# The first two layer norms of each pair of sequences, formed by VectorE in place of ScalarE

## The chip, the cores and the metric

One core of a Trainium2 chip runs the whole kernel. The metric is the device time of one launch in microseconds; the kernel before takes 338.97 us (median of 3 runs, 338.55 to 339.49).

## The reference

The input x holds 32 sequences of 112 tokens with 256 features. A decoder layer with pre-norm is computed in three parts, each fed by a layer norm without weights and added to x:

```python
def _layernorm(x, axis=-1, eps=1e-05):
    m = jnp.mean(x, axis=axis, keepdims=True)
    v = jnp.var(x, axis=axis, keepdims=True)
    return (x - m) / jnp.sqrt(v + eps)

x = x + self_attention(_layernorm(x), w_q, w_k, w_v)              # rotary, causal, one softmax over D=256
x = x + cross_attention(ctx, ctx, _layernorm(x), Wk, Wv, Wq, Wo)  # ctx: 32 x 375 x 256
x = x + top1_of_8_experts(_layernorm(x), router_w, expert_w)      # weighted by the router's probability
```

The norm of part one is called h1 in the kernel, that of part two h2, that of part three h3.

## The kernel before

The 32 sequences are worked on as 16 pairs (G = 2 sequences to a pair, one after the other in the free dimension, 112 tokens on the partitions). A software pipeline runs over steps s = -3 to 17. In step s the engines do the cross attention of pair s, the self attention scores and values of pair s + 1, the first norm, transposes and query and key products of pair s + 2, the statistics of pair s + 3, and the router of pairs s - 1 and s - 2. Five steps are written out at the start and six at the end, and those between are a hardware loop of two steps a turn. After the steps, 35 tiles of 128 rows each go through their expert.

The order of work on each engine is the order in its `step` function; engines meet through semaphores alone. What matters here:

- A norm of pair p runs in four stations. VectorE takes `bn_stats` per sequence (L731, `norm_sums`) and `bn_aggr` (L739, `norm_means`), which leaves mean and variance in `mv`. The Pool engine (`powers`, L1051 to L1062) forms `ve` = variance + eps (L1056), `nmean` = -mean (L1057), `rs` = ve to the power -1/2 (L1059) and `nm` = rs * nmean (L1061), on 112 x 2 numbers each. ScalarE (`norm`, L599 to L605) forms h = rs * x + nm with one ACTIVATE of 112x256 per sequence (L603). TensorE transposes h through the identity.
- n = 0 is h1 (source xs), n = 1 is h2 (source x1), n = 2 is h3 (source row). For n = 2, rstd and shift lie in the row itself, as the rows are scattered to memory and normed a second time, after the experts are chosen, in `tile_norm`.
- ScalarE's step begins with the norm h1 of pair s + 2 (L639). Near its end come the copy of h3T, the norm h2 of pair s + 1 (L702), then `zT_high` of pair s, the copy of the cross attention's result out of PSUM (L706), and `h2T_high` (L713).
- VectorE's step: `cross_residual` (L809), `first_min` (L772), `router_norm` (L731), `route_rows`, `norm_means` for n = 2, `route_row`, ..., `first_residual` x1 (L786), `cross_sum`, `cross_norm` (L731), `norm_means` for n = 1, `rotate` (L762, L763: tq and tk), `first_norm` of pair s + 3 (L731), `zT_low` (L750), router work and `h2T_low`.
- Pool's step: `powers` for n = 2; `scatter` of pair s - 2 (two indirect DMAs, L1094); `h1T_sum` (L1124); `powers` for n = 1; `rotated` (L1069: two adds of 128x224 for qr, two for kr); `powers` for n = 0; `with_bias` (L1077: two adds of 112x256 for x1b).
- TensorE ends its step with `cross_z` (L427), `router_logits` (L456), `cross_transposes` of h2 (L391) and `cross_out` (L340 with wvo and zT), which waits for `zT_low`. The next step begins with `first_scores` (L369), which waits for qr and kr.

Of the kernel before, what the change touches and what calls it, by code (L numbers as in the profile page):

```python
# [21 lines left out]
G = 2  # L22
# [44 lines left out]
def build(nc, x, ctxs, consts, w_self, w_fold, b_fold, w_router, w_expert, b_expert, out):  # L67
    with ExitStack() as stack:
        def sb(name, shape, dt=F32):
            return stack.enter_context(nc.sbuf_tensor(name, shape, dt))  # L70
# [88 lines left out]
        nmean = [sb(f"nmean{n}", [T, G]) for n in range(3)]  # L159
        rs = {(n, k): sb(f"rs{n}{k}", [T, G]) for n in range(2) for k in range(2)}  # L160
        nm = {(n, k): sb(f"nm{n}{k}", [T, G]) for n in range(2) for k in range(2)}
        for k in range(2):
            rs[2, k], nm[2, k] = row[:, k, :, C_RSTD], row[:, k, :, C_SHIFT]
# [63 lines left out]
        (a_self, a_h1, a_h1T, a_v, a_p1, a_pT, a_h2, a_h2T, a_qt, a_xp, a_xpT, a_z, a_h3, a_h3T, a_er, a_fold,  # L227
         a_eh, a_ehT) = (sem(n) for n in (
            "a_self a_h1 a_h1T a_v a_p1 a_pT a_h2 a_h2T a_qt a_xp a_xpT a_z a_h3 a_h3T a_er a_fold "
            "a_eh a_ehT").split())  # L230

        (d_self, d_fold, d_h1T, d_h2T, d_z, d_tq, d_tk, d_min1, d_ri1, d_x1, d_minx, d_rix, d_x2, d_lg, d_mxr, d_dif, d_w,
         d_key, d_idx, d_oh, d_rk2, d_posf, d_base, d_bvo, d_row, d_tab, d_ey, d_eo) = (sem(n) for n in (
            "d_self d_fold d_h1T d_h2T d_z d_tq d_tk d_min1 d_ri1 d_x1 d_minx d_rix d_x2 d_lg d_mxr d_dif d_w "
# [9 lines left out]
        g_pow = [sem(f"g_pow{n}") for n in range(3)]  # L244
# [81 lines left out]
        def _(pe):  # L326
            def first_transposes(p):
                wait(pe, a_h1, p + 1)
                wait(pe, a_qt, (p - 1) * HALF)
                for c in range(HALF):  # L330
                    for g in range(G):
                        m = pe.transpose(ps_T[:, c, g], h1[:, g, c::2], ident[0:T, 0:T])
                m.then_inc(pe_h1T, 1)
# [259 lines left out]
        def _(act):  # L593
# [5 lines left out]
            def norm(p, n, slot, dst, src, done, used):  # L599
                wait(act, g_rs[n], p + 1)  # L600
                wait(act, used, p)
                for g in range(G):
                    a = act.activation(dst[:, g], src(g), ACT.Identity, bias=nm[n, slot][:, g:g + 1],  # L603
                                       scale=rs[n, slot][:, g:g + 1])
                a.then_inc(done, 1)  # L605
# [30 lines left out]
            def step(s, k, half):  # L636
                p = s + 2
                if live(p):
                    norm(p, 0, k, h1, lambda g: xs[:, k, g], a_h1, pe_h1T)  # L639
# [40 lines left out]
                for g in range(G):  # L680
                    if live(s):
                        wait(act, d_minx, s * G + g + 1)
                        wait(act, pe_xpT, (s - 1) * G + g + 1)
                        if g == 0:
                            wait(act, d_rix, s)
                        act.activation(xp[:, g, 0:S], ps_xs[g], ACT.Exp, bias=mnx[:, g:g + 1], scale=-1.0,
                                       accum_out=sumx[:, g:g + 1]).then_inc(a_xp, 1)
                    p = s - 1
                    if g == 0 and live(p):
                        norm(p, 2, 1 - k, h3, lambda g: row[:, 1 - k, g, 0:D], a_h3, pe_h3T)  # L690
# [10 lines left out]
                if live(p):  # L701
                    norm(p, 1, 1 - k, h2, lambda g: x1[:, 1 - k, g], a_h2, pe_h2T)  # L702
# [25 lines left out]
        def _(dve):  # L728
# [51 lines left out]
            def first_residual(p, slot):  # L780
# [3 lines left out]
                wait(dve, a_h2, p - 1)  # L784
# [172 lines left out]
            def step(s, k, half):  # L957
# [83 lines left out]
        def _(pool):  # L1041
# [178 lines left out]
```

## Time and profile before

| | |
|---|---|
| median of 3 runs | 338.97 us |
| span of the profiled execution, first to last instruction | 334.8 us |
| PE, PEld busy | 297.3 us (89%), 259.4 us (77%) |
| DVE, ACT, POOL busy | 230.2 us (69%), 195.8 us (58%), 219.6 us (66%) |
| mean granted clock of TensorE | 0.979 |
| PE busy from 56 to 248 us, of each 16 us | 15.7 to 16.0 us |

The span leaves out what lies around the first and the last instruction; against the median of the runs that is 4.1 us. The time of the profiled execution itself is not shown apart from its span, so 338.97 us stands for it. A busy share is a mean over the whole span; the stages differ: about 40 us of start, twelve to thirteen steps of some 15.3 us in which TensorE hardly pauses, and a last stage with the experts. PE is the matmul queue and PEld the weight load that overlaps it. The profile joins the names h1, h2 and h3 to h, and x1 to x.

### The profile page before, as it was taken

What the parts mean: (1) busy time and instruction counts of PE and PEld (TensorE: products, weight loads), DVE (VectorE), ACT (ScalarE), POOL (GpSimd) and SP (SyncE); (2) the same over time, 40 slices, a digit from 0 to 9 for tenths busy, and PEclk for the clock granted to TensorE, in tenths of its full rate; (3) what the DMA queues carried; (4) which work ended last, traced back from release to release, by engine and by line L of the source; (5) the groups of instructions that cost most, each with busy time, mean ns of one, the idle gap of its engine ahead of it and who ended that gap; (6) DMA issues with size and microseconds to landing.
All of it is one profiled execution on the core that took longest, in us unless ns stands there. A gap on an engine that the chain in (4) does not pass through costs nothing.

```text
span 334.8 us, 8196 instructions
## 1 busy us (share of the span) xinstructions
PE 297.3 (89%) x2174; PEld 259.4 (77%) x2175; DVE 230.2 (69%) x837; ACT 195.8 (58%) x556; POOL 219.6 (66%) x414
## 2 busy tenths in 40 slices
PE   0679999999999999999999999999999879698960
PEld 0667879898989889898989898898978657576750
DVE  2446758686878777686868787776775658777770
ACT  2145566748575666667485756666664548276630
POOL 2339466686957777686968677786934427677772
PEclk9999999999999999999999999999999989899995
DMA  7606793443525151533425251515230045466620
GB/s 263 276 1 215 243 421 108 166 135 124 189 79 200 55 186 55 186 80 161 147 108 199 78 190 55 189 56 188 71 146 28 30 111 159 131 198 208 204 89 16
DMA packets 15862, 48.08 MB, mean 144 GB/s; under 512 B 2535, under 2 KB 10855, under 8 KB 13408
## 3 DMA queue, kind: packets, MB, share of 16 engines
q1 hardware_dynamic: 12192, 38.47, 33.3%
q0 software_dynamic: 3504, 8.96, 8.1%
q10 hardware_dynamic: 144, 0.39, 0.3%
q8 instruction: 9, 0.15, 0.2%
q14 instruction: 13, 0.11, 0.1%
HBM read 38.86 MB, written 9.38 MB: 144 GB/s over the span
## 4 chain that ended last, share of the span: by engine, by line
PE 31%; POOL 21%; issue 19%; DVE 15%; ACT 5%; DMA 4%; POOLq 1%; DVEq 1%; SPq 1%; ACTq 0%
PE bank L340 10%; PE bank L503 7%; POOL routed_rows L1094 5%; POOL rs L1059 3%; POOL h1T_sum L1124 3%; PE bank L411 3%; ACT h L603 3%; DVE st L731 3%; POOL row L1059 3%; PE bank L369 2%; POOL nmean L1057 2%; POOL ve L1056 2%; DVE zT_low L750 2%; PE bank L494 2%; DVE row L809 2%
## 5 line engine op out<-in xcount | busy, mean ns | idle before, releaser
L411 PE MATMUL bank<-cx,qt 128*112 128x375 f32 x128 | 45.6, 479 | 0.0
L427 PE MATMUL bank<-xpT,cx 128*128 128x112 f32 x384 | 45.5, 275 | 0.0
L1094 POOL DMA_INDIRECT routed_rows<-row,pos x32 | 32.2, 1005 | 20.1 <-POOL pos L1088 14.2
L1056 POOL TENSOR_SCALAR ve<-mv 112x2 f32<-112x2 f32 x48 | 10.8, 226 | 51.6 <-DVE mv L739 49.4
L427 PEld LDWEIGHTS bank<-xpT,cx 128*128 128x128 f32 x384 | 44.1, 192 | 0.0
L1109 POOL DMA_INDIRECT out<-eo,eid x35 | 34.9, 998 | 12.0 <-issue 7.0
L503 PE MATMUL bank<-wexp,ehT 128*128 x140 | 38.9, 404 | 0.4 <-ACT ehT L629 0.3
L603 ACT ACTIVATE h<-xs,nm,rs 112x256 f32<-112x256 f32 x32 | 17.5, 594 | 25.7 <-POOL nm L1061 25.7
L603 ACT ACTIVATE h<-x,nm,rs 112x256 f32<-112x256 f32 x32 | 17.5, 593 | 25.0 <-POOL nm L1061 25.0
L503 PEld LDWEIGHTS bank<-wexp,ehT 128*128 128x128 f32 x140 | 25.5, 203 | 3.7 <-issue 1.2
L411 PEld LDWEIGHTS bank<-cx,qt 128*112 128x112 f32 x128 | 20.6, 180 | 9.4 <-ACT qt L658 0.3
L797 DVE TENSOR_REDUCE mnx<-bank 112x1 f32<-112x375 f32 x32 | 17.6, 549 | 15.1 <-PE bank L411 13.6
L620 ACT ACTIVATE eh<-er_rows 128x256 f32<-128x256 f32 x35 | 20.7, 595 | 9.3 <-DMA er_rows<-routed_rows 9.0
L1124 POOL TENSOR_TENSOR h1T_sum<-h1T_high,h1T_low 128x448 f32<-128x448 f32 x16 | 18.5, 1156 | 11.7 <-DVE h1T_low L750 11.5
L1059 POOL TENSOR_TENSOR rs<-ve,mhalf 112x2 f32<-112x2 f32 x32 | 22.9, 715 | 2.7
L1077 POOL TENSOR_TENSOR x1b<-x,bvo 112x256 f32<-112x256 f32 x32 | 22.7, 731 | 0.0
L340 PE MATMUL bank<-h1T_high,wqk_self_high 128*128 128x224 f32 x64 | 20.4, 320 | 1.5 <-DVE h1T_low L750 1.4
L340 PE MATMUL bank<-wvo_high,zT_high 128*112 128x256 f32 x64 | 19.4, 303 | 2.6 <-DVE zT_low L750 2.3
L1069 POOL TENSOR_TENSOR qr<-tq 128x224 f32<-128x224 f32 x32 | 20.4, 654 | 1.8 <-DVE tq L763 1.8
L494 PE MATMUL bank<-cst,eh 128*128 128x128 f32 x70 | 14.8, 295 | 7.5 <-DVE ey L940 3.9
L1069 POOL TENSOR_TENSOR kr<-tk 128x224 f32<-128x224 f32 x32 | 20.4, 656 | 0.0
L494 PEld LDWEIGHTS bank<-cst,eh 128*128 128x128 f32 x70 | 9.7, 150 | 12.8 <-issue 4.7
(154 smaller groups left out, 925.2 us busy)
## 6 DMA issues: line engine op xcount, KB each, us to landing
cx<-in_ctxs SPq DMA_DIRECT2D x16, 1518.0 KB, 6.4
er_rows<-routed_rows SPq DMA_DIRECT2D x35, 130.0 KB, 2.2
xs<-in_x SPq DMA_DIRECT2D x16, 224.0 KB, 2.6
wexp<-in_w_expert SPq DMA_DIRECT2D x1, 2048.0 KB, 7.7
routed_rows<-padt POOLq DMA_DIRECT2D x2, 520.0 KB, 5.6
wfold<-in_w_fold SPq DMA_DIRECT2D x1, 1024.0 KB, 7.9
bexp<-in_b_expert SPq DMA_DIRECT2D x1, 1024.0 KB, 10.1
cst<-in_consts SPq DMA_DIRECT2D x1, 724.0 KB, 5.5
```

The source lines that it names most:

```text
L340: m = pe.matmul(ps, a[x], b[y], start=(n == 0 and i == 0), stop=(n == len(pairs) - 1 and i == 2))
L411: m = pe.matmul(ps_xs[g], qt[:, c, g], cx[:, slot, g, NAT + c * S:NAT + (c + 1) * S], start=(c == 0), stop=(c == HALF - 1))
L427: m = pe.matmul(ps_z[c][:, g], cx[:, slot, g, n * D + c * P:n * D + (c + 1) * P], xpT[:, g, n], start=(n == 0), stop=(n == ST - 1))
L494: m = pe.transpose(ps_tile[k][:, c * P:(c + 1) * P], eh[:, k, c * P:(c + 1) * P], ident)
L503: m = pe.matmul(ps_tile[k][:, D:2 * D], ehT[:, k, c], wexp[:, bass.ds(starts[k] + c * D, D)], start=(c == 0), stop=(c == HALF - 1))
L603: a = act.activation(dst[:, g], src(g), ACT.Identity, bias=nm[n, slot][:, g:g + 1], scale=rs[n, slot][:, g:g + 1])
L1059: pool.tensor_tensor(rs[n, slot][:, :], ve[n][:, :], mhalf[0:T, :], ALU.pow).then_inc(g_pow[n], 1)
L1069: a = pool.tensor_tensor(dst[:, c].rearrange("p g t -> p (g t)"), t[:, 0, c], t[:, 1, 1 - c], ALU.add)
L1077: a = pool.tensor_tensor(x1b[:, slot, g], x1[:, slot, g], bvo[:, :], ALU.add)
L1094: pool.indirect_dma_start(out=scratch, out_offset=bass.IndirectOffsetOnAxis(ap=pos[:, slot, g:g + 1].bitcast(U32), axis=0), in_=row[:, slo ...
L1109: pool.indirect_dma_start(out=out_rows, out_offset=bass.IndirectOffsetOnAxis(ap=eid[:, k:k + 1], axis=0), in_=eo[:, k], in_offset=None, bo ...
L1124: pool.tensor_tensor(h1T_sum[:, :, :, :], h1T[0][:, :, :, :].bitcast(F32), h1T[1][:, :, :, :].bitcast(F32), ALU.add).then_inc(g_h1T, 1)
```

## The change

The norms h1 and h2 go from ScalarE to VectorE, as (x - mean) * rstd in one `tensor_scalar` of two operations with two per-partition operands. With that, Pool's `nmean` and `nm` go for n = 0 and 1, and `powers` signals behind `rs`. For n = 2 all four small operations stay, `nmean` under a semaphore of its own. On VectorE h1 of pair s + 2 stands behind `first_min` and ahead of `router_norm`, and h2 of pair s + 1 behind `rotate` and ahead of `first_norm`. The wait of `first_residual` for the end of h2 on ScalarE goes, as both are on VectorE now. The semaphores a_h1 and a_h2 become d_h1 and d_h2.

```diff
@@ tensor
             def first_transposes(p):
-                wait(pe, a_h1, p + 1)
+                wait(pe, d_h1, p + 1)
...
             def cross_transposes(p):
-                wait(pe, a_h2, p + 1)
+                wait(pe, d_h2, p + 1)
@@ scalar, step
-                    norm(p, 0, k, h1, lambda g: xs[:, k, g], a_h1, pe_h1T)
...
-                    norm(p, 1, 1 - k, h2, lambda g: x1[:, 1 - k, g], a_h2, pe_h2T)
@@ vector
+            def normed(p, n, slot, dst, src, done, used):
+                wait(dve, g_rs[n], p + 1)
+                wait(dve, used, p)
+                for g in range(G):
+                    a = dve.tensor_scalar(dst[:, g], src(g), mv[n][:, g, 0:1], rs[n, slot][:, g:g + 1],
+                                          ALU.subtract, ALU.mult)
+                a.then_inc(done, 1)
...
             def first_residual(p, slot):
...
-                wait(dve, a_h2, p - 1)
@@ vector, step
                 if live(s + 1):
                     first_min(s + 1)
+                if live(s + 2):
+                    normed(s + 2, 0, k, h1, lambda g: xs[:, k, g], d_h1, pe_h1T)
                 if live(s - 1):
                     router_norm(s - 1, 1 - k)
...
                     rotate(s + 2)
+                if live(s + 1):
+                    normed(s + 1, 1, 1 - k, h2, lambda g: x1[:, 1 - k, g], d_h2, pe_h2T)
                 if live(s + 3):
                     first_norm(s + 3, 1 - k, (half + k) * 16 + 32)
@@ gpsimd, powers
                 if n < 2:
-                    wait(pool, (a_h1, a_h2)[n], p - 1)
+                    wait(pool, (d_h1, d_h2)[n], p - 1)
                 pool.sem_inc(g_gate)
-                pool.tensor_scalar(ve[n][:, :], mv[n][:, :, 1], EPS, None, ALU.add)
-                pool.tensor_scalar(nmean[n][:, :], mv[n][:, :, 0], -1.0, None, ALU.mult).then_inc(g_ve[n], 1)
+                pool.tensor_scalar(ve[n][:, :], mv[n][:, :, 1], EPS, None, ALU.add).then_inc(g_ve[n], 1)
+                if n == 2:
+                    pool.tensor_scalar(nmean2[:, :], mv[n][:, :, 0], -1.0, None, ALU.mult).then_inc(g_nmean, 1)
                 pool.wait_ge(g_ve[n], p + 1)
-                pool.tensor_tensor(rs[n, slot][:, :], ve[n][:, :], mhalf[0:T, :], ALU.pow).then_inc(g_pow[n], 1)
-                pool.wait_ge(g_pow[n], p + 1)
-                pool.tensor_tensor(nm[n, slot][:, :], rs[n, slot][:, :], nmean[n][:, :], ALU.mult
-                                   ).then_inc(g_rs[n], 1)
+                if n < 2:
+                    pool.tensor_tensor(rs[n, slot][:, :], ve[n][:, :], mhalf[0:T, :], ALU.pow).then_inc(g_rs[n], 1)
+                else:
+                    pool.tensor_tensor(rs[n, slot][:, :], ve[n][:, :], mhalf[0:T, :], ALU.pow).then_inc(g_pow, 1)
+                    pool.wait_ge(g_nmean, p + 1)
+                    pool.wait_ge(g_pow, p + 1)
+                    pool.tensor_tensor(nm2[slot], rs[n, slot][:, :], nmean2[:, :], ALU.mult).then_inc(g_rs[n], 1)
```

## Rows read from the trace of the kernel before

**Rows 1.** The page, part 1: busy time and share of each engine.
```profile
PE 297.3 (89%) x2174; PEld 259.4 (77%) x2175; DVE 230.2 (69%) x837; ACT 195.8 (58%) x556; POOL 219.6 (66%) x414
```

**Rows 2.** A stage: PE, PEld, DVE, ACT, POOL busy; granted clock, DMA, GB/s.
```profile
168.00:184.00 16.00, 15.94 (x130) 14.37 (x129) 12.00 (x46) 10.76 (x36) 11.91 (x24) 1.00 0.40 143
```

**Rows 3.** Chain of waits, 149 to 182 us: start us, us, what.
```profile
178.85 0.46 ACT h L603
...
180.04 0.36 DVE zT_low L750
```

**Rows 4.** Timeline of PE, PEld: start us, us, instruction, [idle before, releaser].
```profile
43.11 0.37 PE L340 MATMUL bank<-wvo_high,zT_high 128*112 128x256 f32 x1 [0.36 <-DVE zT_low L750]
...
180.44 0.17 PEld L340 LDWEIGHTS bank<-wvo_high,zT_high 128*112 128x112 f32 x1 [0.27 <-DVE zT_low L750]
...
180.45 0.37 PE L340 MATMUL bank<-wvo_high,zT_high 128*112 128x256 f32 x1
...
226.41 0.37 PE L340 MATMUL bank<-wvo_high,zT_high 128*112 128x256 f32 x1 [0.23 <-DVE zT_low L750]
```

**Rows 5.** Timeline of DVE, 168 to 182 us.
```profile
168.82 0.75 DVE L731 BATCH_NORM_STATS2 st<-row 112x6 f32<-112x256 f32 x2
...
178.46 0.74 DVE L731 BATCH_NORM_STATS2 st<-xs 112x6 f32<-112x256 f32 x2
...
179.70 0.69 DVE L750 TENSOR_TENSOR zT_low<-bank,zT_high 128x224 fp32r<-128x224 f32 x2 [0.51 <-ACT zT_high L610]
```

**Rows 6.** Timeline of POOL, 168 to 182 us.
```profile
170.35 0.22 POOL L1056 TENSOR_SCALAR ve<-mv 112x2 f32<-112x2 f32 x1 [1.79 <-DVE mv L739]
...
176.71 0.23 POOL L1056 TENSOR_SCALAR ve<-mv 112x2 f32<-112x2 f32 x1
...
177.00 0.23 POOL L1057 TENSOR_SCALAR nmean<-mv 112x2 f32<-112x2 f32 x1
...
177.31 0.72 POOL L1059 TENSOR_TENSOR rs<-ve,mhalf 112x2 f32<-112x2 f32 x1
...
178.27 1.27 POOL L1069 TENSOR_TENSOR qr<-tq 128x224 f32<-128x224 f32 x2
```

**Rows 7.** Timeline of ACT, 168 to 182 us.
```profile
178.34 1.09 ACT L603 ACTIVATE h<-x,nm,rs 112x256 f32<-112x256 f32 x2 [1.19 <-POOL nm L1061]
...
179.34 0.58 ACT L610 ACTIVATE zT_high<-bank 128x224 fp32r<-128x224 f32 x2
```

**Rows 8.** DVE by line and shape: busy us, mean ns, idle before.
```profile
L786 DVE SCALAR_TENSOR_TENSOR x<-bank,ri,xs 112x256 f32<-112x256 f32 x32 | 14.0, 480 | 5.2 <-PE bank L383 5.2
...
L899 DVE TENSOR_SCALAR tab_row<-off,w 1x24 int32<-1x24 f32 x1 | 0.2, 225 | 0.1
...
L950 DVE CAST up<-cst 112x112 bf16<-112x112 f32 x1 | 0.2, 219 | 0.8 <-DMA cst<-in_consts 0.8
...
L902 DVE TENSOR_SCALAR exc<-ex 1x24 f32<-1x24 f32 x1 | 0.2, 165 | 0.0
...
L955 DVE COPY base<-cst 112x8 f32<-112x8 f32 x1 | 0.2, 161 | 0.0
```

**Rows 9.** Timelines, 240 to 245 us; then L834: ns min/median/max, first, last start.
```profile
241.86 0.79 DVE L830 TENSOR_TENSOR dif<-lg,mxr 112x16 f32<-112x16 f32 x1
...
242.69 0.65 DVE L834 SCALAR_TENSOR_TENSOR key<-dif,cst 112x16 f32<-112x16 f32 x1
...
241.89 1.42 POOL L1077 TENSOR_TENSOR x1b<-x,bvo 112x256 f32<-112x256 f32 x2
...
L834 DVE SCALAR_TENSOR_TENSOR key<-dif,cst x16: 174/174/653, 58.4 to 281.4; 112x16 f32<-112x16 f32 x16
```

**Rows 10.** Timelines of DVE, then ACT, in the first 58 us.
```profile
7.89 0.41 DVE L1024 TENSOR_TENSOR wqk_self_low<-wself,wqk_self_high 128x256 fp32r<-128x256 f32 x1
...
8.39 1.09 ACT L603 ACTIVATE h<-xs,nm,rs 112x256 f32<-112x256 f32 x2 [2.60 <-POOL nm L1061]
...
20.11 0.37 ACT L665 ACTIVATE p<-sm,mn 112x112 f32<-112x112 f32 x1
```

More of the change, by code:

```diff
@@ L158, in build @@
         ve = [sb(f"ve{n}", [T, G]) for n in range(3)]
-        nmean = [sb(f"nmean{n}", [T, G]) for n in range(3)]
+        nmean2 = sb("nmean2", [T, G])
         rs = {(n, k): sb(f"rs{n}{k}", [T, G]) for n in range(2) for k in range(2)}
-        nm = {(n, k): sb(f"nm{n}{k}", [T, G]) for n in range(2) for k in range(2)}
+        nm2 = [row[:, k, :, C_SHIFT] for k in range(2)]
         for k in range(2):
-            rs[2, k], nm[2, k] = row[:, k, :, C_RSTD], row[:, k, :, C_SHIFT]
+            rs[2, k] = row[:, k, :, C_RSTD]
         big = sb("big", [1, E, FULL])
@@ L225, in build @@
             "pe_lg pe_rank pe_fold pe_eT pe_ey").split())
-        (a_self, a_h1, a_h1T, a_v, a_p1, a_pT, a_h2, a_h2T, a_qt, a_xp, a_xpT, a_z, a_h3, a_h3T, a_er, a_fold,
+        (a_self, a_h1T, a_v, a_p1, a_pT, a_h2T, a_qt, a_xp, a_xpT, a_z, a_h3, a_h3T, a_er, a_fold,
          a_eh, a_ehT) = (sem(n) for n in (
-            "a_self a_h1 a_h1T a_v a_p1 a_pT a_h2 a_h2T a_qt a_xp a_xpT a_z a_h3 a_h3T a_er a_fold "
+            "a_self a_h1T a_v a_p1 a_pT a_h2T a_qt a_xp a_xpT a_z a_h3 a_h3T a_er a_fold "
             "a_eh a_ehT").split())
-        (d_self, d_fold, d_h1T, d_h2T, d_z, d_tq, d_tk, d_min1, d_ri1, d_x1, d_minx, d_rix, d_x2, d_lg, d_mxr, d_dif, d_w,
+        (d_self, d_fold, d_h1, d_h2, d_h1T, d_h2T, d_z, d_tq, d_tk, d_min1, d_ri1, d_x1, d_minx, d_rix, d_x2, d_lg, d_mxr, d_dif, d_w,
          d_key, d_idx, d_oh, d_rk2, d_posf, d_base, d_bvo, d_row, d_tab, d_ey, d_eo) = (sem(n) for n in (
-            "d_self d_fold d_h1T d_h2T d_z d_tq d_tk d_min1 d_ri1 d_x1 d_minx d_rix d_x2 d_lg d_mxr d_dif d_w "
+            "d_self d_fold d_h1 d_h2 d_h1T d_h2T d_z d_tq d_tk d_min1 d_ri1 d_x1 d_minx d_rix d_x2 d_lg d_mxr d_dif d_w "
             "d_key d_idx d_oh d_rk2 d_posf d_base d_bvo d_row d_tab d_ey d_eo").split())
@@ L243, in build @@
         g_ve = [sem(f"g_ve{n}") for n in range(3)]
-        g_pow = [sem(f"g_pow{n}") for n in range(3)]
+        g_pow, g_nmean = sem("g_pow"), sem("g_nmean")
         g_rs = [sem(f"g_rs{n}") for n in range(3)]
@@ L597, in _, with norm @@
             act.activation(wqk_self[0][:, 1], wself[:, 1], ACT.Copy).then_inc(a_self, 1)
-            def norm(p, n, slot, dst, src, done, used):
+            def norm(p, n, by, dst, src, done, used):
                 wait(act, g_rs[n], p + 1)
@@ L602, in norm @@
                 for g in range(G):
-                    a = act.activation(dst[:, g], src(g), ACT.Identity, bias=nm[n, slot][:, g:g + 1],
-                                       scale=rs[n, slot][:, g:g + 1])
+                    a = act.activation(dst[:, g], src(g), ACT.Identity, bias=by(g)[0], scale=by(g)[1])
                 a.then_inc(done, 1)
@@ L636, in step @@
             def step(s, k, half):
-                p = s + 2
-                if live(p):
-                    norm(p, 0, k, h1, lambda g: xs[:, k, g], a_h1, pe_h1T)
                 p = s - 2
@@ L689, in step @@
                     if g == 0 and live(p):
-                        norm(p, 2, 1 - k, h3, lambda g: row[:, 1 - k, g, 0:D], a_h3, pe_h3T)
+                        norm(p, 2, lambda g: (nm2[1 - k][:, g:g + 1], rs[2, 1 - k][:, g:g + 1]), h3, lambda g: row[:, 1 - k, g, 0:D], a_h3, pe_h3T)
                 p = s
@@ L700, in step @@
                 p = s + 1
-                if live(p):
-                    norm(p, 1, 1 - k, h2, lambda g: x1[:, 1 - k, g], a_h2, pe_h2T)
                 p = s
@@ L735, in norm_means @@
                 dve.wait_ge(d_st[n], p + 1)
-                wait(dve, g_ve[n], p)
+                wait(dve, g_nmean if n == 2 else g_ve[n], p)
                 dve.sem_inc(d_gate)
```

## The prediction

> **What bounds the kernel now.** I read the page first for the busy shares, then the stages, and then the chain of waits with the timelines of all engines in one step. TensorE is busy 89% of the span and VectorE (DVE) 69% [rows 1]. In a stage of the middle TensorE is busy 15.94 of 16 us at a granted clock of 1.00, so taking work from ScalarE gains nothing by itself [rows 2]. What can be gained or lost is the small gap in which TensorE does wait, and the chain of waits shows where: h of ScalarE, then DVE's second zT_low at 180.04 us [rows 3]. The cross output at 180.45 us starts behind it, and its weight load had idled 0.27 us [rows 4]. So TensorE has some 0.3 us a step to give back, and everything beyond the end of zT_low pushes the step out one for one. The thirteen steps from pair 0, whose cross output starts at 43.11 us, to pair 12 at 226.41 us are alike, 183.3 / 12 = 15.3 us apart [rows 4]. I cost one of them and multiply by 13.
>
> The reader should see three tracks in the step that ends at 180.45 us. DVE is through with rotate at 178.46 us and starts the statistics of the next x (0.74 us for two). It then waits 0.51 us for zT_high and runs two zT_low from 179.70 to 180.39 us [rows 5]. Pool's ve for h2 starts at 176.71, rs at 177.31, and its adds for qr, two in 1.27 us, at 178.27 us [rows 6]. ScalarE starts h2 at 178.34 us, takes 1.09 us for two, and has zT_high queued behind it [rows 7].
>
> **The change part by part.**
>
> *ScalarE loses h1 and h2*, 2 x 1.09 us a step [rows 7]. In the steady step this brings only one thing: zT_high no longer stands behind h2, so DVE's wait of 0.51 us goes [rows 5]. DVE itself is what is late next.
>
> *DVE gains four tensor_scalar of 112x256.* None of this size is in the trace. Upper end: a DVE instruction of this shape with a per-partition operand took 480 ns, and two in a row cost the queue some 0.80 us (I take 0.08 us of overlap for each, as two bn_stats show) [rows 5, 8]. Lower end: the CAST of 112 numbers from SBUF to SBUF took 219 ns against 161 for the COPY of 8, or 0.56 ns a number, so 161 + 248 x 0.56 = 300 ns; the operand read per partition adds some 60 ns (225 against 165) [rows 8]. I take 360 ns, as CAST and COPY also have one source in SBUF: 0.28 us of queue each, 0.56 us for a pair of them.
>
> *h1 on DVE* stands ahead of the statistics of row, and so ahead of Pool's ve at 170.35 us, before which Pool sat idle 1.79 us for just this [rows 6]. All that Pool does from there to the end of the step is one run of work, its two scatters among it, so it comes 0.56 us later. Ahead of first_transposes h1 itself has cover: DVE is at it from 168.82 us [rows 5].
>
> *Pool loses nmean and nm.* nmean stood between ve and rs: 177.31 - 177.00 = 0.31 us [rows 6]. So ve for h2 starts at 176.71 + 0.56 = 177.27, rs at 177.57, and rs ends at 178.29 us; with nm gone the first qr add starts at about 178.25 us, as before. The halves cancel on this queue.
>
> *h2 on DVE* needs rs (178.29 us) and its own turn (178.46 us). Without anything else it would issue until 178.46 + 0.56 = 179.02, the statistics until 179.02 + 0.66 = 179.68, and zT_low end at 180.37 us against 180.39: no change to speak of [rows 5].
>
> *But both engines then want SBUF at once*, and this is the term that decides. At 241.86 us DVE started dif, an instruction on 16 numbers with both inputs in SBUF, beside Pool's two x1b adds. It took 0.79 us, to 242.65; the next, key, took 0.65 us, to 243.34, where it otherwise takes 174 ns. The two x1b adds took 1.42 us from 241.89, so each ended about when one DVE instruction did [rows 9]. So an instruction of DVE that reads through two ports stands still for a whole Pool add, one per instruction. If a tensor_scalar at 0.56 ns a number reads through both ports as well, it meets the four adds for qr and kr, which follow rs on Pool directly. The first add runs from 178.25 to about 178.90 us (1.27 / 2) and DVE's first h2 waits for it from 178.46, then runs 0.17 us to 179.07. The second add was next in line, 0.62 us to 179.69, and the second h2 ends at 179.86 us. Statistics from 179.78 to 180.44, zT_low to 181.13 us: 0.74 us later than 180.39 a step. That TensorE's gap was already open there is no help, as the cross output starts behind zT_low.
>
> The Trainium skill, page "SBUF — State Buffer", section "SBUF: two separate sides", states this as a rule: a DVE op in a 2-port mode, or with two inputs in SBUF, and a GpSimd op take a shared port pair by an exclusive lock, and the loser waits for the whole instruction of the other. Dif and key agree with the half on two inputs. By the rule the sum is the one with the 0.74 us; if it held for two inputs alone, it would be the one without.
>
> *The start* gains. The first h1 began on ScalarE at 8.39 and ended at 9.48 us, with TensorE waiting for it. DVE is free at 7.89 + 0.41 - 0.08 = 8.22 us and done with two at 8.86: -0.6 us. The second h1 held up p on ScalarE until 20.11 us; without it I estimate another -0.6 us [rows 10]. Together -1.2 us.
>
> *The end.* From pair 13 on Pool reaches its adds with less load, and h2 of the last pair meets the x1b adds instead. DVE has waits of its own there that cover it, and I cost it at nothing; without that cover it would be 0.74 us each for two steps, +1.5.
>
> **The sum.** 13 x 0.74 - 1.2 = +8.4 us. On the span of 334.8 us that is 343.2, and with the 4.1 us around it, by the median of the runs, 338.97 + 8.4 = 347.4 us. Bounds of the step: nothing at all at the lower end, and a gain of up to 0.1 us if a tensor_scalar costs less than I take; at the upper end each h2 loses a further turn, 2 x 0.62 us more.
>
> **The rivals.**
> 1. *No lock against one-source instructions.* The step stays as computed, -0.02 us, or -0.1 us with a tensor_scalar at 300 ns: 338.97 - 1.2 - (0.3 to 2) = 335.8 to 337.5 us, say 337, faster. One mechanism on the other side: zT_high leaves ScalarE's queue early and DVE fits h2 into the 0.51 us it waited. It decides below a pair cost of about 0.56 us. For it: all other DVE instructions of this size have one input in PSUM or are bn_stats, and none is seen blocked. Against it: 0.56 ns a number is twice the rate of the others, which one port hardly gives.
> 2. *One lock, not two.* DVE keeps its turn once it has the port: h2 waits 0.44 us for the first add and passes with both: +0.2 us a step, 13 x 0.2 - 1.2 = +1.4, 340.4 us. Against it: key waited anew after dif.
> 3. *The tensor_scalar runs at the rate of the others*, 0.80 us a pair, one port, no lock. Pool is 0.80 - 0.30 later than now, rs ends at 178.53, h2 starts at 178.58, zT_low ends at 180.73: +0.34 us, 13 x 0.34 - 1 = +3.4, 342.4 us.
> 4. *More than two turns lost*, or Pool's scatter held up by DVE too: up to 0.74 + 0.62 us a step, 355 us.
>
> **How the numbers follow.** Forecast (two turns lost) 0.48, its own range 344.5 to 350; rival 1 0.19; rival 2 0.13; rival 3 0.11; rival 4 0.09. About 0.3% (1 us) is what a measurement of this kernel can tell from no change. Faster by more than that: rival 1, 0.19. Within: the edges of rivals 1 and 2, 0.07. Slower: 0.74. The range takes in the forecast, rivals 2 and 3, and most of rival 1: 336.8 to 350.5 us.
>
> **What would show it.** In the changed profile: tensor_scalar of h2 (x1 as source) at 0.36 us if free, and stretched to 0.6 us and more if locked, ending with Pool's qr and kr adds; that of h1 (xs) at 0.36 us, as Pool is idle then. ve for h3 0.56 us later behind the cross output. zT_high on ScalarE without h ahead of it, and DVE no longer idle before zT_low. The weight load of the cross output idle for 0.9 to 1.0 us in place of 0.27, the steps 16.0 us apart. The prediction is wrong if h2 shows 0.36 us each beside running adds, or if the second h2 is not blocked, or if TensorE's gap doesn't follow zT_low.

## The result and the profile after

The kernel after takes 347.76 us (median of 4 runs, 346.82 to 350.31), the one before 338.92 (338.55 to 339.49) on the same chip. The ratio is 1.0267, with a 95% interval of 1.0222 to 1.0312: slower by 8.8 us. Times are medians of all runs of a kernel, and ratios compare its fast runs alone, as some runs, at a lower granted clock, are over 1.5% longer than the fastest of the same kernel. The profiled execution took 346.82 us for a span of 345.0.

The page of the kernel after, the span and the busy shares ([rows 1] of before):

```profile
span 345.0 us, 8134 instructions
PE 298.8 (87%) x2174; PEld 260.5 (76%) x2175; DVE 259.7 (75%) x901; ACT 166.5 (48%) x492; POOL 206.9 (60%) x350
```

ScalarE has given up its norms, as meant, and nothing is gained by that. The same stage as in [rows 2], from 168 to 184 us, read from the busy time of each engine in that window:

```profile
168.00:184.00 16.00, 15.32 (x124) 13.66 (x122) 13.38 (x48) 8.27 (x26) 10.70 (x20) 1.00 0.38 126
```

TensorE is busy 15.32 us of 16 where it was 15.94, at the same granted clock of 1.00: it waits more. The waits of the weight loads say for what (us in all, times, longest); the first row is of the kernel before:

```profile
PEld bank L340 <- DVE zT_low L750: 5.8, 16, 0.6
...
PEld bank L340 <- DVE zT_low L752: 11.9, 16, 0.9
...
PEld bank L391 <- DVE h L740: 4.1, 5, 1.7
```

6.1 us of the growth is ahead of the cross output, behind zT_low. Another 2.6 us stands ahead of the transposes of h2, which wait for h2 itself (4.1 us, where they waited 1.5 us for ScalarE's h before); 1.7 us of it is one wait, for the h2 of pair 14. The timeline of TensorE and its weight loads gives the steps ([rows 4] of before):

```profile
43.53 0.37 PE L340 MATMUL bank<-wvo_high,zT_high 128*112 128x256 f32 x1 [0.65 <-DVE zT_low L752]
...
170.91 0.17 PEld L340 LDWEIGHTS bank<-wvo_high,zT_high 128*112 128x112 f32 x1 [0.86 <-DVE zT_low L752]
...
234.44 0.37 PE L340 MATMUL bank<-wvo_high,zT_high 128*112 128x256 f32 x1 [0.56 <-DVE zT_low L752]
```

In the steady step the gap is 0.86 us, where it was 0.27 and 0.37 us in turn. The starts of this instruction cut both spans into stretches:

| stretch (start of the cross output) | before, us | after, us | difference |
|---|---|---|---|
| start of the span to pair 0 | 43.11 | 43.53 | +0.42 |
| pair 0 to pair 12 | 183.30 | 190.91 | +7.61 |
| pair 12 to pair 15 | 42.39 | 44.98 | +2.59 |
| pair 15 to the end of the span | 66.0 | 65.6 | -0.4 |
| span | 334.8 | 345.0 | +10.2 |

Twelve steps of 15.27 us became twelve of 15.91. In both kernels the cross output starts 0.05 us behind the end of the second zT_low, and rotate ends some 13.3 us behind the cross output before it. What grew is the piece between: from the end of rotate to the end of zT_low it took 1.85 and 1.95 us in turn, and takes 2.50 and 2.64. What stretches it is in VectorE's and Pool's timelines of one step ([rows 5, 6] of before). VectorE:

```profile
168.19 1.42 DVE L740 TENSOR_SCALAR h<-x,mv,rs 112x256 f32<-112x256 f32 x2
169.53 0.74 DVE L725 BATCH_NORM_STATS2 st<-xs 112x6 f32<-112x256 f32 x2
170.19 0.66 DVE L752 TENSOR_TENSOR zT_low<-bank,zT_high 128x224 fp32r<-128x224 f32 x2
...
174.51 0.73 DVE L740 TENSOR_SCALAR h<-xs,mv,rs 112x256 f32<-112x256 f32 x2
```

Pool:

```profile
167.12 0.23 POOL L1061 TENSOR_SCALAR ve<-mv 112x2 f32<-112x2 f32 x1
167.43 0.72 POOL L1066 TENSOR_TENSOR rs<-ve,mhalf 112x2 f32<-112x2 f32 x1
168.14 1.32 POOL L1078 TENSOR_TENSOR qr<-tq 128x224 f32<-128x224 f32 x2
169.42 1.33 POOL L1078 TENSOR_TENSOR kr<-tk 128x224 f32<-128x224 f32 x2
```

The same instruction, on operands of the same size, takes 0.73 us for the two of h1 (174.51), while Pool has nothing to do, and 1.42 us for the two of h2 (168.19), while Pool runs qr. The two h2 end at 169.61 us, 0.15 us behind the end of qr's second add (168.14 + 1.32 = 169.46). VectorE doesn't wait for zT_high any more; the line of zT_low has no idle in front.

All instructions of the new line, by their source (smallest, median and largest ns, first and last start in us):

```profile
L740 DVE TENSOR_SCALAR h<-xs,mv,rs x32: 402/408/826, 8.6 to 238.2; 112x256 f32<-112x256 f32 x32
L740 DVE TENSOR_SCALAR h<-x,mv,rs x32: 525/743/2283, 26.3 to 265.7; 112x256 f32<-112x256 f32 x32
```

h1 takes 408 ns and is seldom disturbed; h2 takes 743 ns in the median, and none of its 32 gets by with 408. By the trace, 31 of the 32 end 148 to 156 ns behind the end of an add of Pool, and one 208 ns.

### The profile page after: what moved, and what is told of

The parts are those of the page before. It is cut to its first block, busy times and chain, and to the rows that moved or that the text cites. A ratio compares the mean times of both kernels' runs of the same rounds, so it can differ in the third digit from the quotient of the medians.

```text
span 345.0 us, 8134 instructions
## 1 busy us (share of the span) xinstructions
PE 298.8 (87%) x2174; PEld 260.5 (76%) x2175; DVE 259.7 (75%) x901; ACT 166.5 (48%) x492; POOL 206.9 (60%) x350
## 4 chain that ended last, share of the span: by engine, by line
PE 48%; DVE 29%; issue 10%; DMA 4%; POOL 3%; ACT 1%; DVEq 1%; SPq 1%; POOLq 1%; ACTq 0%
PE bank L340 14%; PE bank L411 10%; PE bank L503 7%; DVE st L725 6%; DVE h L740 5%; PE bank L383 4%; PE bank L358 4%; DVE x L787 3%; PE bank L369 3%; DVE tq L765 2%; PE bank L332 2%; DVE tk L764 2%; DVE tk L765 2%; DVE zT_low L752 2%; DMA cst<-in_consts 2%
## 5 line engine op out<-in xcount | busy, mean ns | idle before, releaser
L503 PE MATMUL bank<-wexp,ehT 128*128 x140 | 38.2, 398 | 0.9 <-ACT ehT L628 0.7
L654 ACT ACTIVATE qt<-bank,bqk 128x224 f32<-128x224 f32 x32 | 14.3, 447 | 44.4 <-PE bank L340 44.4
L503 PEld LDWEIGHTS bank<-wexp,ehT 128*128 128x128 f32 x140 | 24.8, 197 | 4.2 <-issue 1.6
L609 ACT ACTIVATE zT_high<-bank 128x224 fp32r<-128x224 f32 x32 | 11.4, 358 | 29.2 <-PE bank L427 29.2
L740 DVE TENSOR_SCALAR h<-x,mv,rs 112x256 f32<-112x256 f32 x32 | 23.3, 767 | 1.4 <-POOL rs L1066 1.3
L1078 POOL TENSOR_TENSOR kr<-tk 128x224 f32<-128x224 f32 x32 | 21.2, 682 | 0.0
L494 PE MATMUL bank<-cst,eh 128*128 128x128 f32 x70 | 14.0, 283 | 7.7 <-DVE ey L941 4.7
## 6 DMA issues: line engine op xcount, KB each, us to landing
bexp<-in_b_expert SPq DMA_DIRECT2D x1, 1024.0 KB, 10.2
```

The source lines that it names most:

```text
L503: m = pe.matmul(ps_tile[k][:, D:2 * D], ehT[:, k, c], wexp[:, bass.ds(starts[k] + c * D, D)], start=(c == 0), stop=(c == HALF - 1))
L740: a = dve.tensor_scalar(dst[:, g], src(g), mv[n][:, g, 0:1], rs[n, slot][:, g:g + 1], ALU.subtract, ALU.mult)
L1078: a = pool.tensor_tensor(dst[:, c].rearrange("p g t -> p (g t)"), t[:, 0, c], t[:, 1, 1 - c], ALU.add)
```

## The experiments

The theory: h2 comes between Pool's adds, and an instruction of VectorE that reads one SBUF tensor at this rate and an instruction of Pool exclude one another on SBUF. The rivals: VectorE simply has more to do (the time is that of the added instructions); h1 delays Pool's chain and through it everything; the stall is some property of the operands and not of SBUF.

### Keep Pool's adds behind h2

One line in Pool's program, behind the powers for h2:

```diff
                     powers(s + 1, 1, 1 - k)
+                    wait(pool, d_h2, s + 2)
                 if live(s + 2):
                     rotated(s + 2)
```

> The changed kernel with one wait more: Pool waits for h2 of the pair on VectorE before its adds for qr and kr (and before x1b of the last pair). Nothing of VectorE's own work changes. Lock theory (a tensor_scalar on VectorE stands still while Pool adds): each h2 takes 0.41 us as h1 does beside an idle Pool, in place of 0.67 to 0.75 us; zT_low ends about 2.0 us behind rotate in place of 2.6; steps of 15.3 us in place of 15.9; kr ends some 0.6 us later, still ahead of the scores that need it; the time falls to 338 to 340 us. Rival (the 112x256 norms are simply more work for VectorE, or h2 is slow by its own operands): h2 stays at 0.7 us, the added wait only makes qr and kr later, 347 to 352 us.

340.4 us (338.66 to 342.34) against 338.23 before, ratio 1.0072 (1.0037 to 1.0107), 0.4 us above the range given for the lock. VectorE's work is all there, and three quarters of the loss are gone. The timeline, h2 on VectorE and the adds on Pool, then the routing behind them:

```profile
165.46 0.74 DVE L740 TENSOR_SCALAR h<-x,mv,rs 112x256 f32<-112x256 f32 x2
...
167.76 0.44 DVE L831 TENSOR_TENSOR dif<-lg,mxr 112x16 f32<-112x16 f32 x1
168.24 0.59 DVE L835 SCALAR_TENSOR_TENSOR key<-dif,cst 112x16 f32<-112x16 f32 x1
```

```profile
166.27 1.28 POOL L1078 TENSOR_TENSOR qr<-tq 128x224 f32<-128x224 f32 x2 [0.85 <-DVE h L740]
167.50 1.29 POOL L1078 TENSOR_TENSOR kr<-tk 128x224 f32<-128x224 f32 x2
```

h2 is 0.74 us for the two, and Pool stands idle 0.85 us for it. From pair 0 to pair 12 the steps are 15.39 us apart (44.23 to 228.93). What is left of the cost comes with the adds, which are later now. They meet dif and key, small instructions that otherwise take 0.17 us each and here take 0.44 and 0.59. And kr is ready later for the scores with which TensorE begins the next step: their weight load begins less than 0.4 us behind the end of the last kr add, where it was over 1.0 us before, and idles 0.2 us in every second step of the loop, where it did not idle before. How much each of the two costs is not shown.

### h2 in four instructions

Only h2's instructions are halved; the amount of data is the same:

```diff
                 for g in range(G):
-                    a = dve.tensor_scalar(dst[:, g], src(g), mv[n][:, g, 0:1], rs[n, slot][:, g:g + 1],
-                                          ALU.subtract, ALU.mult)
+                    for c in range(n + 1):
+                        part = slice(c * D // (n + 1), (c + 1) * D // (n + 1))
+                        a = dve.tensor_scalar(dst[:, g, part], src(g)[:, part], mv[n][:, g, 0:1],
+                                              rs[n, slot][:, g:g + 1], ALU.subtract, ALU.mult)
```

> The changed kernel with each h2 written as two tensor_scalar of 112x128, four for a pair of sequences. Lock theory with one lost turn for each instruction: each of the four ends about 0.1 us behind one of Pool's four adds, the pair takes about 2.6 us in place of 1.4, steps of 17.1 us, 361 to 365 us. Rival (both engines share the bandwidth and the work takes as long as its bytes need): the pair takes 1.4 us plus the fixed cost of two more instructions, 0.15 to 0.4 us, 350 to 353 us.

371.26 us (365.49 to 373.54), ratio 1.0889 (1.0751 to 1.1027). The direction is that of a price for each instruction; the size is above both forecasts. In the profiled execution most steps are 17.0 and 17.3 us in turn, as forecast (17.1), but the three from 149.80 to 207.29 us take 57.5 us, 6.1 more than at 17.14 each, at a granted clock of 0.83 to 0.91 (1.00 in the stretches around). The 64 instructions of h2, and one step of VectorE and of Pool:

```profile
L742 DVE TENSOR_SCALAR h<-x,mv,rs x64: 333/690/2069, 26.7 to 288.2; 112x128 f32<-112x128 f32 x64
```

```profile
128.79 2.44 DVE L742 TENSOR_SCALAR h<-x,mv,rs 112x128 f32<-112x128 f32 x4
```

```profile
128.66 1.26 POOL L1080 TENSOR_TENSOR qr<-tq 128x224 f32<-128x224 f32 x2
129.89 1.26 POOL L1080 TENSOR_TENSOR kr<-tk 128x224 f32<-128x224 f32 x2
```

Half the data, and the median falls only from 743 to 690 ns: that is near the length of an add (1.26 / 2 = 0.63 us), and not of the instruction, whose shortest is 333 ns. Here four instructions lose four turns, 128.66 to 131.15 us for the adds, 128.79 to 131.23 for h2. In two steps (164.65 and 184.82 us) the first of the four took 2.07 us. That was not in the theory: one instruction standing through more than one add.

### h1 back on ScalarE, and h2 back on ScalarE

The two halves of the change apart. With h1 on ScalarE again, Pool forms its shift as before, and the core of the edit is:

```diff
+                if live(p):
+                    norm(p, 0, lambda g: (nm1[k][:, g:g + 1], rs[0, k][:, g:g + 1]), h1, lambda g: xs[:, k, g], a_h1, pe_h1T)
...
-                if live(s + 2):
-                    normed(s + 2, 0, k, h1, lambda g: xs[:, k, g], d_h1, pe_h1T)
```

> One part undone: h1 is formed by ScalarE from scale and shift as before, with Pool's nmean and nm for it; only h2 is on VectorE. Lock theory: Pool's adds start some 0.6 us earlier, and h2, ready at the same time as before, meets the second of them instead of the first and the third after that: still two lost turns, steps of 15.8 to 15.9 us, 346 to 348 us. Rival (the 0.65 us of h1 ahead of the router's statistics, which pushes Pool's whole chain, is what costs): steps of 15.3 us, 338 to 340 us.

361.9 us (359.35 to 364.79), ratio 1.0735 (1.0642 to 1.0827): a miss, and a plain one. Half of the change costs over two and a half times the whole of it. The instructions of h2, then VectorE in one step, then Pool:

```profile
L747 DVE TENSOR_SCALAR h<-x,mv,rs x32: 400/743/2149, 27.0 to 278.8; 112x256 f32<-112x256 f32 x32
```

```profile
177.27 2.31 DVE L747 TENSOR_SCALAR h<-x,mv,rs 112x256 f32<-112x256 f32 x2
```

```profile
176.60 1.27 POOL L1085 TENSOR_TENSOR qr<-tq 128x224 f32<-128x224 f32 x2
177.84 1.26 POOL L1085 TENSOR_TENSOR kr<-tk 128x224 f32<-128x224 f32 x2
```

The adds run without a break from 176.60 to 179.10 us. Without h1 on VectorE Pool is ahead of it, h2 comes when the first add is over, and it ends at 179.58, its first instruction behind the last of the four adds and the second in a free 0.40 us. So one instruction stood through the three adds that were left. In the loop the first took 1.87 to 2.15 us. The steps are 17.08 us apart (44.55 to 249.54); most are 16.8 us, and three of 18.1 to 18.3 us have a granted clock of 0.91 or 0.92 in place of 1.00.

With h2 on ScalarE again, by the same kind of edit:

```diff
+                if live(p):
+                    norm(p, 1, lambda g: (nm1[1 - k][:, g:g + 1], rs[1, 1 - k][:, g:g + 1]), h2, lambda g: x1[:, 1 - k, g], a_h2, pe_h2T)
...
-                if live(s + 1):
-                    normed(s + 1, 1, 1 - k, h2, lambda g: x1[:, 1 - k, g], d_h2, pe_h2T)
```

> The other part undone: h2 is formed by ScalarE as before, only h1 is on VectorE. No tensor_scalar meets Pool's adds. If the lock is all that costs: steps of 15.3 us, 338 to 340 us. If h1 ahead of the router's statistics costs on its own once h2 depends on nm again: ve for h3 and all of Pool's chain come 0.65 us later, with it nm, h2 and zT_high on ScalarE, zT_low ends 0.65 us later, steps of 15.9 us, 346 to 348 us. I expect the second: Pool's chain had no slack in the kernel before.

345.63 us (343.73 to 345.96), 0.4 us below the range given, ratio 1.0206 (1.0124 to 1.0288). The reason is the one that was given, h1 ahead of the statistics that Pool waits for: Pool's ve for h3 starts 5.81 us behind the cross output at 170.26 us, where it was 5.15 (165.20 to 170.35 us before, [rows 6]). ScalarE's timeline, then VectorE's:

```profile
168.15 1.09 ACT L607 ACTIVATE h<-x,nm,rs 112x256 f32<-112x256 f32 x2 [1.99 <-POOL nm L1078]
```

```profile
169.52 0.69 DVE L758 TENSOR_TENSOR zT_low<-bank,zT_high 128x224 fp32r<-128x224 f32 x2 [1.31 <-ACT zT_high L613]
```

ScalarE waits for nm, zT_high stands behind h2, and VectorE is idle 1.31 us before zT_low, where it was 0.51 [rows 5]. So each half alone is a loss, by different ways: h1 by what it delays on Pool, h2 by the adds.

### What the instruction costs by itself

h1's two instructions take constants in place of their operands per partition, none for one and the mean alone for the other, so the result is not the norm:

```diff
+                if n == 0:
+                    dve.tensor_scalar(dst[:, 0], src(0), 0.0, 1.0, ALU.subtract, ALU.mult)
+                    dve.tensor_scalar(dst[:, 1], src(1), mv[n][:, 1, 0:1], 1.0,
+                                      ALU.subtract, ALU.mult).then_inc(done, 1)
+                    return
```

> The changed kernel, in which h1 of the first sequence is tensor_scalar with two constants (0 and 1) and h1 of the second with the mean as operand and the constant 1: rstd is left out of both and the mean of the first, so the output is not the reference's. Pool is idle beside h1. With two elements a cycle: about 0.30 us for the first, 0.36 for the second, against 0.41 with two operands. With one element a cycle: 0.41 us for the first, as other 256-element instructions take, and the operands then cost nothing. The time stays at 345 to 348 us.

```profile
L740 DVE TENSOR_SCALAR h<-xs x16: 280/289/345, 8.2 to 238.5; 112x256 f32<-112x256 f32 x16
L741 DVE TENSOR_SCALAR h<-xs,mv x16: 341/347/823, 8.4 to 238.7; 112x256 f32<-112x256 f32 x16
```

289 ns with no operand, 347 with one, 408 with two: some 60 ns for each. One run took 349.51 us, 1.5 us above the range that I gave; 16 x 0.18 us of saved VectorE work doesn't show in a single execution.

### h2 read from PSUM

The same instruction, at the same place, beside the same adds, but its source is the bank of the first output. The residual and the softmax sum are not in it, so the result is not the norm either, and TensorE waits for h2 before it writes that bank again:

```diff
-                    normed(s + 1, 1, 1 - k, h2, lambda g: x1[:, 1 - k, g], d_h2, pe_h2T)
+                    normed(s + 1, 1, 1 - k, h2, lambda g: ps_y[:, g], d_h2, pe_h2T)
```

> The changed kernel with the source of h2 in PSUM: it reads the unscaled attention output in place of x1, so the residual and the softmax's sum are left out of h2, and TensorE waits for h2 before it writes that bank again. VectorE and Pool work side by side as in the changed kernel. If it is the two SBUF ports that Pool and VectorE take from each other: h2 is one element a cycle, 0.5 us each, and is not held up; steps of 15.4 to 15.5 us, 340 to 343 us. If any VectorE instruction that reads rs or writes SBUF beside Pool's adds is held up: 0.7 us each or more, 347 us or more.

340.95 us (339.33 to 341.66), ratio 1.0086 (1.0053 to 1.0119).

```profile
L741 DVE TENSOR_SCALAR h<-bank,mv,rs x32: 530/535/544, 26.0 to 256.8; 112x256 f32<-112x256 f32 x32
```

```profile
164.83 0.99 DVE L741 TENSOR_SCALAR h<-bank,mv,rs 112x256 f32<-112x256 f32 x2
```

```profile
164.78 1.26 POOL L1079 TENSOR_TENSOR qr<-tq 128x224 f32<-128x224 f32 x2
```

It starts 0.05 us behind qr, as h2 does in the kernel after, and isn't held by a nanosecond that one can see: 530 to 544 ns over all 32. With its source in PSUM it is 127 ns slower than alone in SBUF (535 against 408), and 208 ns faster than what it took in truth (743). The operands and the place are not the cause, then; the source is. That it lies in SBUF isn't enough by itself. The statistics of xs, also 256 numbers from SBUF, follow h2 in the kernel after, and run beside the kr adds (169.53 us above) without being held, 401 to 429 ns over all 32:

```profile
L725 DVE BATCH_NORM_STATS2 st<-xs 112x6 f32<-112x256 f32 x32 | 11.8, 410 | 5.2 <-DMA xs<-in_x 5.2
```

What is held is the instruction with an SBUF source that reads it at the faster rate (289 ns without operands, against 410 here), beside Pool's adds. The same instruction made to read SBUF at the slower rate was not run.

The Trainium skill, page "SBUF — State Buffer", section "SBUF: two separate sides", describes such an exclusion: a two-port instruction of VectorE and one of GpSimd share a pair of ports as an exclusive lock, and one of them blocks in full. The trace agrees: a held h2 ends 0.15 us behind the end of an add, so it stands for what is left of it, and the adds hardly lengthen (1.32 us for two against 1.27). On the length of the wait the runs go beyond one instruction of the other engine, and there the measurement decides: with h1 on ScalarE the first h2 took 1.87 to 2.15 us.

### h1 behind the routing rows

Is it h1's place that hurts? It moves out of the way of the router's statistics, and so Pool gets ahead of VectorE:

```diff
-                if live(s + 2):
-                    normed(s + 2, 0, k, h1, lambda g: xs[:, k, g], d_h1, pe_h1T)
                 if live(s - 1):
                     router_norm(s - 1, 1 - k)
...
                     route_row(s - 2)
+                if live(s + 2):
+                    normed(s + 2, 0, k, h1, lambda g: xs[:, k, g], d_h1, pe_h1T)
```

> The changed kernel with one move: h1 goes behind the router's statistics and route_row on VectorE. Pool's chain starts 0.65 us earlier, so h2 arrives in the second of Pool's four adds and not in the first, as in the run with h1 back on ScalarE, where a first h2 in the loop took 1.9 to 2.1 us and ended behind the last add. If the point of arrival decides between one lost turn and all: first h2 of 1.9 us or more, steps of 16.8 us, 357 to 363 us. If it was ScalarE or the layout of that kernel: 0.7 us each, steps of 15.9 us or less, 345 to 348 us.

359.82 us (354.73 to 362.98), ratio 1.071 (1.065 to 1.077); the three shortest runs, 354.73 to 359.19 us, are 1.056 times the mean of the runs before. VectorE, then Pool:

```profile
171.89 2.48 DVE L740 TENSOR_SCALAR h<-x,mv,rs 112x256 f32<-112x256 f32 x2
```

```profile
171.40 1.27 POOL L1078 TENSOR_TENSOR qr<-tq 128x224 f32<-128x224 f32 x2
172.63 1.26 POOL L1078 TENSOR_TENSOR kr<-tk 128x224 f32<-128x224 f32 x2
```

A sensible move by itself, and it costs more than the change: here h2 arrives 0.49 us into the first add, and its first instruction stands through all four (2.15 us). In the steps between it arrives 0.08 us into the second add and stands through the three that are left (1.95 us). That is what was seen with h1 on ScalarE, and here h1 is on VectorE. The gap of the cross output's weight load is 0.86 us in these steps of some 17 us too: what comes on top of it is TensorE's wait for h2 ahead of the transposes, 0.9 and 1.1 us in turn.

### Two versions to win it back

Both keep Pool's wait for h2 and h1 behind the routing row. The first also moves the statistics of the next x behind zT_low:

```diff
-                if live(s + 3):
-                    first_norm(s + 3, 1 - k, (half + k) * 16 + 32)
                 if live(s):
                     for c in range(HALF):
                         low_part(zT[1][:, c], ps_z[c], zT[0][:, c], s * HALF + c, a_z, pe_o, s, d_z)
+                if live(s + 3):
+                    first_norm(s + 3, 1 - k, (half + k) * 16 + 32)
```

> A version meant to gain: h2 on VectorE with Pool waiting for it before its adds, as in the run with that wait; h1 behind route_row, so that Pool's chain starts as early as in the kernel before; and the statistics of pair s + 3 (first_norm) behind zT_low in place of ahead of it. zT_low then ends about 1.6 us behind rotate in place of 2.0, and TensorE's gap of 0.3 us a step closes: steps of 15.0 to 15.1 us. dif and key (two inputs in SBUF) now meet the kr adds and lose up to 0.8 us, which h2T_low must absorb. If that is absorbed: 334 to 337 us, ratio 0.987 to 0.997. If it is not: 338 to 341 us, ratio 1.00 to 1.01.

339.3 us (337.86 to 341.26) against 338.72, ratio 1.0029 (0.9998 to 1.0061). The steps stayed at 15.40 us (43.69 to 228.50). dif still meets a kr add (0.57 us at 168.10, and again at 183.43), but that isn't where TensorE waits. The weight load of the cross output idles no more in the steps of the loop; that of the scores does, where it waited 1.2 us in all before:

```profile
PEld bank L369 <- issue: 8.5, 16, 2.2
```

In the loop it is 0.28 and 0.54 us in turn, and at 168.72 us the load starts 0.07 us behind the end of the last kr add. So the wait that was taken from zT_low came back behind kr: Pool, held until h2 is done at the end of rotate, ends its adds too late.

The second puts h2 between the two halves of rotate as well:

```diff
                 if live(s + 2):
-                    rotate(s + 2)
+                    rotate(s + 2, 0)
                 if live(s + 1):
                     normed(s + 1, 1, 1 - k, h2, lambda g: x1[:, 1 - k, g], d_h2, pe_h2T)
+                if live(s + 2):
+                    rotate(s + 2, 1)
```

> As the version with zT_low ahead of the statistics, but h2 stands between the two halves of rotate on VectorE (behind tq, ahead of tk), where it waits for rs some 0.3 us; Pool then starts its adds 0.7 us earlier and is through with kr before dif and key come. zT_low ends 0.1 to 0.2 us later than in the other version. Steps of 15.0 to 15.2 us, 334 to 337 us; if the wait for rs costs more than the meeting of dif and key with kr saves, it is the slower of the two by 1 to 2 us.

334.39 us (332.81 to 336.91), ratio 0.9885 (0.9847 to 0.9923): faster than both kernels, and 1.1% faster than the one before. VectorE, then Pool:

```profile
176.78 0.73 DVE L740 TENSOR_SCALAR h<-x,mv,rs 112x256 f32<-112x256 f32 x2 [0.34 <-POOL rs L1068]
...
178.50 0.68 DVE L752 TENSOR_TENSOR zT_low<-bank,zT_high 128x224 fp32r<-128x224 f32 x2
...
180.37 0.17 DVE L831 TENSOR_TENSOR dif<-lg,mxr 112x16 f32<-112x16 f32 x1
```

```profile
177.60 1.27 POOL L1080 TENSOR_TENSOR qr<-tq 128x224 f32<-128x224 f32 x2 [0.85 <-DVE h L740]
178.83 1.29 POOL L1080 TENSOR_TENSOR kr<-tk 128x224 f32<-128x224 f32 x2
```

h2 runs while Pool waits for it, the adds run beside the rest of rotate and zT_low, which read a bank and aren't held, and dif begins when the last add is over (180.12): 0.17 us. The weight load of the scores no longer idles in the loop; it starts some 0.5 us behind the last kr add. TensorE is busy all of the 16 us from 168 to 184:

```profile
168.00:184.00 16.00, 16.00 (x131) 14.52 (x130) 13.45 (x53) 8.89 (x29) 10.63 (x19) 1.00 0.39 134
```

What of this is the order and what the wait? The same version, with the wait alone taken out:

```diff
                     powers(s + 1, 1, 1 - k)
-                    wait(pool, d_h2, s + 2)
```

> The fastest version (h2 between the halves of rotate, h1 late, zT_low ahead of the statistics) without Pool's wait for h2. Both engines then start at the end of rs: Pool its two qr adds, VectorE h2; the kr adds can't follow, as tk stands behind h2 on VectorE. If Pool's wait is what keeps the version free of the lock: h2 takes 0.65 to 0.75 us each in place of 0.41, tk and zT_low come 0.7 us later, steps of 15.5 to 15.8 us, 341 to 345 us. If the order alone made it fast: h2 stays at 0.41 us, steps of 15.0 to 15.1 us, 333 to 336 us.

352.83 us (350.96 to 355.39), ratio 1.0452 (1.0371 to 1.0533). In this version the wait alone is worth 0.0567 of the time before (1.0452 - 0.9885), some 19 us. The instructions of h2 and one step on VectorE, then Pool:

```profile
L740 DVE TENSOR_SCALAR h<-x,mv,rs x32: 399/746/1371, 25.3 to 267.3; 112x256 f32<-112x256 f32 x32
```

```profile
170.46 1.70 DVE L740 TENSOR_SCALAR h<-x,mv,rs 112x256 f32<-112x256 f32 x2 [0.62 <-POOL rs L1068]
```

```profile
170.40 1.27 POOL L1080 TENSOR_TENSOR qr<-tq 128x224 f32<-128x224 f32 x2
```

The direction was expected, the size was not (341 to 345). h2 arrives 0.06 us into the first add, as near to its start as in the kernel after, and yet its first instruction stands through both adds of qr (1.37 us). So it does in eleven of the fifteen pairs that meet qr; in the other four (pairs 0, 1, 2 and 5) it arrives as early, 0.05 to 0.07 us into the first add, and loses one turn. So how early it arrives isn't what decides between one add and a whole run of them.

## Why the prediction came out as it did

**The bound.** Right: the cross output starts behind zT_low, and the steps grew by what zT_low was late. The gap of the weight load went from 0.27 to 0.86 us (0.9 to 1.0 forecast). What the forecast did not have is TensorE's second wait, for h2 itself ahead of its transposes; in the steady step it is some 0.13 us at every second cross output, and 1.7 us ahead of the transposes of pair 14.

**h1's cost.** 0.65 us a pair against 0.56, 408 ns each against 360. The error is one term: the operand read per partition was counted once at 60 ns, and there are two of them. CAST plus one operand gave the 347 ns of the run with one operand nearly to the point.

**Pool's halves cancel.** Near enough. rs begins 0.31 us behind ve, and qr begins where rs ends. What mattered was how Pool and VectorE meet: h2 arrives 0.05 us into the first add (168.19 against 168.14), and 0.14 us in the step behind it, where 0.21 was forecast.

**Two turns lost.** The step of the forecast that carried it, and it held: h2 loses one turn for each of its instructions in the steady step (1.42 us for two, 0.73 in the free), with Pool's wait it loses none, and with a source in PSUM none either. The size was 0.74 us a step and measured 0.63 (7.61 / 12). The forecast let h2 run 0.17 us between the two adds and the second add start behind it, 1.44 us from the start of the first to the end of the second; they took 1.32. By my sum that is 8.3 us for the 13 steps, pair 0's 0.66 with them, in place of 9.6.

**The start, -1.2 us, was wrong.** p comes at 19.18 us where it came at 20.11 [rows 10], so 0.9 us was there in place of 1.2. The first part was the one missed: VectorE comes to the first h1 at 8.59 us and not at 8.22, as its work ahead of it starts later (7.54 against 7.17 us, behind a DMA), and the first transposes start at 9.46 where they started at 9.63, 0.17 us earlier and not 0.6. Then the gain melts away. Pair 0's own h2 meets adds too (its two took 576 and 742 ns), and its transposes start 0.55 us earlier (27.60 against 28.15); mnx of pair 0 starts at 33.97 us against 34.21, a gain of 0.24, and the cross output of pair 0 then starts 0.42 us late, behind the held h2 of pair 1, a step's loss of 0.66. The term left out that a time won ahead of h2 can be lost at h2. What took the 0.31 us between the transposes and mnx is not shown.

**The end, 0, was wrong.** +2.59 us from pair 12 to pair 15, of which 1.73 us fall on the step to pair 13's cross output and 0.86 on that to pair 14's. The first is the lock. The waits of VectorE that were to cover it stood ahead of zT_low and were for zT_high behind h2 on ScalarE; now h2 itself stands there. VectorE, then Pool, near 248 us:

```profile
247.70 3.01 DVE L740 TENSOR_SCALAR h<-x,mv,rs 112x256 f32<-112x256 f32 x2
```

```profile
247.34 1.27 POOL L1078 TENSOR_TENSOR qr<-tq 128x224 f32<-128x224 f32 x2
248.57 1.26 POOL L1078 TENSOR_TENSOR kr<-tk 128x224 f32<-128x224 f32 x2
249.80 1.50 POOL L1086 TENSOR_TENSOR x1b<-x,bvo 112x256 f32<-112x256 f32 x2
```

The first instruction took 2.28 us, past the four adds, and the second waited for x1b again, 3.01 us for the two where 0.73 is free. At 264.97 us the next h2 took 1.55 us for two beside the x1b adds, 0.82 more than free. But the 0.86 us of that step can't be put down to it. TensorE's two waits there, for h2 and for zT_low, are 0.37 and 0.21 us, and were 0.47 and 0.57 before. What differs is the granted clock, before and then after:

```profile
248.00:264.00 16.00, 14.08 (x97) 10.98 (x95) 8.55 (x31) 9.39 (x27) 7.84 (x19) 1.00 0.05 15
...
250.00:266.00 16.00, 14.97 (x104) 13.21 (x104) 9.74 (x37) 7.65 (x25) 6.92 (x14) 0.89 0.27 102
```

From 252 to 256 us it was 0.62, right behind the wait of 1.7 us at h2; the kernel before had such a stretch later, 0.61 from 272 to 276 us. Whether the held h2 moved it there isn't shown.

**The sum.** +8.4 forecast; the medians moved by 8.8 and the two spans by 10.2. Start and end were missed by some 1.0 and 2.6 us upward (0.9 of the latter in the step with the lower clock), the steps by 1.3 (9.6 against 8.3) and the stretch behind pair 15 by 0.4 downward, and the 4.1 us around the span, which I took over from the median, were 1.8 in the profiled execution of after and 1.8 to 1.9 in every other run for which both are known, so the span of 334.8 us is that of an execution some 2 us shorter than the median. So the closeness of the total owes something to terms that cancel; what is shown by the runs is the mechanism and its size in the steady step.

**The rivals.** No lock (337) falls with the runs in which Pool waits for h2, h1 is back on ScalarE, and h2 reads PSUM. One lock (340.4) falls in the timeline: the second h2 is held too. The slower rate (342.4) falls on 408 ns. More turns lost (355) doesn't happen in the steady step, but does in pair 14, and it is what the runs with h1 on ScalarE (361.9), with h1 late (359.82) and without the wait (352.83) show.

## What to carry to other kernels

A move from ScalarE to VectorE is priced by what Pool does at that moment and not by VectorE's busy share: an SBUF-to-SBUF tensor_scalar cost 408 ns alone and 525 to 2283 ns beside Pool's adds, 743 in the median. Look for where the two engines' timelines meet, and put Pool's elementwise work behind the short VectorE instruction with one semaphore wait: 0.85 us of Pool's idle time took the ratio from 1.0267 to 1.0072. The wait has a price on the other side, what is later on Pool then: it took h2 between the halves of rotate, h1 behind the routing rows and the statistics behind zT_low to bring the ratio to 0.9885. A reordering that lets Pool run ahead may do harm for the same reason (h1 late: 1.071), so change the order and the wait together.

## What was not expected of the hardware

A held VectorE instruction sometimes waits for one Pool add and sometimes for the whole run of back-to-back adds: 1.37 us for two adds, 1.87 to 2.28 us for three or four. It was all of them where h2 came in the middle of one (h1 late, 0.49 us into the first) or just behind the first (h1 on ScalarE); in the kernel after, 0.05 us into the first, it was one; in the last version, 0.06 us in, it was both in most pairs and one in some. Within the kernel after, h2 came 0.33 us into the first add at 231.94 us and lost one turn, and 0.36 us in at 247.70 us and stood through all four. What chooses is open. No run was made to vary the moment of arrival alone.

Each operand read per partition costs some 60 ns on this instruction (289, 347, 408 ns), so that the form with mean and rstd pays 120 ns for not needing a shift.
